# Splitting transfers of 125 partitions as 120 and 5 instead of 112 and 13

**Profile.** The page is one execution under the profiler, slowest core; times in us unless marked ns, Lnnn a source line. Parts: engine busy times, 40 slices in busy tenths (PEclk is TensorE's granted clock), DMA queues, the critical chain, the costliest instruction groups (busy, mean ns, idle before and its releaser), DMA issues.

```text
span 936.3 us, 8822 instructions
## 1 busy us (share of the span) xinstructions
PE 516.8 (55%) x2319; PEld 360.0 (38%) x2320; DVE 617.7 (66%) x1663; ACT 204.9 (22%) x460; POOL 575.7 (61%) x607
## 2 busy tenths in 40 slices
PE   1937766647850475737710483204993388888810
PEld 1927752223320234323400241203783276666610
DVE  3699964698972894779902997992776833333336
ACT  1304001131111210240102102000346243333300
POOL 1067777777777777777777777705600667777710
PEclk9955555765765575555555556556885599999965
DMA  6189210414411414122411441121280023233368
GB/s 158 24 300 380 57 25 23 145 27 143 153 33 27 144 27 159 26 82 90 158 26 27 139 158 28 27 120 25 48 311 28 23 85 96 91 98 97 93 162 257
DMA packets 45891, 96.38 MB, mean 103 GB/s; under 512 B 16739, under 2 KB 30110, under 8 KB 44449
## 3 DMA queue, kind: packets, MB, share of 16 engines
q1 hardware_dynamic: 21135, 64.65, 19.9%
q0 software_dynamic: 20384, 29.24, 12.7%
q10 hardware_dynamic: 4338, 2.12, 0.9%
HBM read 52.56 MB, written 44.36 MB: 104 GB/s over the span
## 4 chain that ended last, share of the span: by engine, by line
POOL 49%; issue 20%; PE 11%; DVE 10%; DMA 7%; ACTq 2%; ACT 1%; SPq 0%; POOLq 0%; DVEq 0%
POOL edge_buf L513 39%; POOL expert_rows L575 5%; DVE edge_buf L1356 3%; DMA xT<-expert_rows 3%; POOL xn_grad L563 3%; POOL zd_rows L528 2%; DMA xn_grad<-xn_table,in_row 2%; PE bank L807 2%; PE bank L977 2%; PE bank L816 2%; PE bank L946 2%; PE bank L992 1%; ACTq L610 1%; PE bank L1041 1%; DVE xT L1529 1%
## 5 line engine op out<-in xcount | busy, mean ns | idle before, releaser
L513 POOL DMA_INDIRECT edge_buf<-zu_table,src_i x416 | 393.8, 947 | 126.8 <-issue 126.8
L889 PE MATMUL bank<-wkv,xT 128*125 128x512 f32 x100 | 79.8, 943 | 84.8 <-DVE hbuf L1246 83.6
L932 PE MATMUL bank<-w_sb,hbuf 128*125 128x256 f32 x100 | 45.2, 598 | 85.0 <-DVE acc L1263 85.0
L1329 DVE TENSOR_TENSOR zd_buf<-bank,edge_buf 128x512 f32<-128x512 f32 (+1 forms) x54 | 33.7, 667 | 84.6 <-DMA edge_buf<-zu_table,src_i 82.7
L1356 DVE TENSOR_TENSOR_SCAN edge_buf<-bank,s_last,edge_buf 128x84 f32<-128x84 f32 (+2 forms) x340 | 85.4, 334 | 0.1
L1567 DVE TENSOR_TENSOR zd_buf<-bank,hbuf 128x256 f32<-128x256 f32 x56 | 23.8, 425 | 79.6 <-PE bank L1051 79.6
L1314 DVE TENSOR_TENSOR_SCAN zd_buf<-bank,z_last,zd_buf 128x84 f32<-128x84 f32 (+1 forms) x256 | 73.3, 367 | 0.0
L575 POOL DMA_INDIRECT expert_rows<-zd_buf,out_row x56 | 57.0, 1018 | 24.0 <-issue 14.8
L563 POOL DMA_INDIRECT xn_grad<-xn_table,in_row x56 | 55.1, 985 | 21.3 <-issue 16.1
L889 PEld LDWEIGHTS bank<-wkv,xT 128*125 128x125 f32 x100 | 25.0, 276 | 109.2 <-DVE hbuf L1246 84.9
L932 PEld LDWEIGHTS bank<-w_sb,hbuf 128*125 128x125 f32 x100 | 26.7, 291 | 95.1 <-DVE acc L1263 87.9
(11 more groups left out here) (343 smaller groups left out, 1059.4 us busy)
## 6 DMA issues: line engine op xcount, KB each, us to landing
zd_rows<-hbuf SPq DMA_DIRECT2D x1, 13312.0 KB, 48.6
edge_states<-edge_buf SPq DMA_DIRECT2D x4, 3024.0 KB, 9.4
zd_buf<-zd_rows SPq DMA_DIRECT2D x4, 2688.0 KB, 9.6
edge_buf<-zu_table,src_i POOLq DMA_INDIRECT x416, 2.4
edge_buf<-expert_rows SPq DMA_DIRECT2D x4, 1120.0 KB
acc<-in_x SPq DMA_DIRECT2D x5, 560.0 KB
xn_table<-edge_buf SPq DMA_DIRECT2D x5, 560.0 KB
out<-acc SPq DMA_DIRECT2D x5, 560.0 KB
```

Source lines behind the costliest of these rows:

```text
L513: gp.indirect_dma_start(out=slot[c % 2][:, j, 0:KR], out_offset=None, in_=zu_dram, in_offset=bass.IndirectOffsetOnAxis(ap=src_i[:, AT[c] + ...
L889: mm(bank[t % 2][0:P, :], xT[:, c, t * P:(t + 1) * P], wkv[:, c, :], start=c == 0, stop=False)
L932: mm(y_psum, hT[:, g % 2, m, u * P:(u + 1) * P], w2_sb[:, m, :], start=m == 0, stop=False)
```

**Starting point.**

| what | before |
|---|---|
| time, median of 3 runs (lowest, highest) | 935.78 us (933.02, 942.44) |
| profiled execution: its own time, span | 938.54 us, 936.3 us |
| VectorE busy | 617.7 us (66%) |
| GpSimd busy | 575.7 us (61%) |
| TensorE matmul busy | 516.8 us (55%) |
| mean DMA rate over the span | 103 GB/s |
| SyncE's queue (q1): packets, data, share of 16 engines | 21135, 64.65 MB, 19.9% |
| chain that ended last: GpSimd, issue, TensorE, VectorE, DMA | 49%, 20%, 11%, 10%, 7% |

**Computes.**

```python
xn = _layernorm(x, axis=-1)
x = x + gnn(xn, U, Dmat, head_w, edge_index) + mix(xn[None], ...)[0]
# gnn: ZU = einsum('nd,kdr->knr', Z, U); zs, zd = ZU[:, src], ZU[:, dst]
#      softmax of (zs*zd).sum(-1)/sqrt(R) over the edges of each dst,
#      weighted segment sum of zs, projection back, gradient step, relu
x = x + moe(_layernorm(x, axis=-1)[None], ...)[0]
# moe: router softmax, top 2 of 8 experts; out = tokens + sum of combine * (gelu(t@w1+b1)@w2+b2)
```

**Modification.** Two constants are changed. All transfers of 125 partitions cut at 120 instead of 112, and the two index loads of 127 full partitions do likewise. The number of transfers, their order, the semaphores and the increments waited for stay.

```diff
-PARTS = ((0, 112), (112, P))
+PARTS = ((0, 120), (120, P))
 PART_INC = 16 * len(PARTS)
...
-        EDGE_PARTS = ((0, 112), (112, FULL))
+        EDGE_PARTS = ((0, 120), (120, FULL))
         EDGE_INC = 16 * (len(EDGE_PARTS) + 1)
```

**Outcome.** Change in run time: +0.75%.

The changed kernel takes 947.69 us (median of 20 runs, 939.37 to 950.24). The kernel before, timed beside it, takes 941.02 us (median of 20 runs, 933.02 to 944.25). The ratio is 1.0075 with a 95% interval of 1.0051 to 1.0098, so the change costs 5 to 9 us. The profiled execution took 947.3 us, with a span of 945.1 us against 936.3 us.

The account below looks back on a forecast made before the run. GpSimd's chain of indirect transfers bounds the kernel, DMA engines the stretches around it. End loads 3.5, last store 0.4, start 1.5 and other stores 0.5 us sum to 5.9: 941.7 from 935.8 us; predicted 941, 934 to 947 in 8 of 10.

Parts of the forecast that it names:

- That the DMA engines are the limit where the change acts: Input loading and end: the sixteen DMA engines limit both, mean share 1.04 at 10 to 15 us, 1.03 at 906 to 910.
- That a transfer's partitions are dealt evenly to as many engines as divide them: All cut transfers, supposed: busiest engine carries 8 rows a group with 112 and 13, 9 with 120 and 5, one resting.
- The loads at the end, 3.5 us: Loading expert rows back, about 31 us from first issue at 896.76 us: an eighth more on the busiest engine, 3.5 us longer.
- The last store, 0.4 us: Last output store, some 4 us after the last additions begin to end: 0.4 us longer.
- The start, 1.5 us: Input loading, about 15 us: adds 1.5 us to the ScalarE wait, a transfer issue of 11.88 us ending at 17.80 us.
- The stores of the projected table and of the normalised rows, 0.5 us: Stores of the projected table and of the normalised rows: together add 0.5 us.
- The sum, 5.9 us, on 935.8 us: Whole kernel: the added terms cost 5.9 us, taking it from 935.8 us to 941.7 us.
- That part of the loss is not paid if the engines share a limit: Start and end: a limit shared by engines, as 218 GB/s at full share allows, would spare part of the loss; unsized.
- That the transfers close up behind the smaller piece and the kernel is faster: Strongest opposite case: transfers cost by their small piece, 5 rows for 13; loads shrink 5% of 46 us, giving 933.5 us.

**Why the prediction was right in its mechanism and missed the range.**

**The main cause is the end, where five engines carry nine partitions of each group in place of eight.** There the expert rows are loaded back in five groups, added and stored. From the first issue of these loads to the end of the span the changed kernel takes 43.6 us against 39.5 us. With the new cut in these loads and the output stores alone it takes 44.3 us, and the kernel is slower by a ratio of 1.003 (1.0007 to 1.0054). The step of the prediction that failed is another: the time of 935.8 us to which it added the loss. Six cuts of the loads at the end were compared, in one profile each:

| loads of a group | engines in use | most partitions on one | groups apart | issue to last additions |
|---|---|---|---|---|
| 112 and 13 (before) | 16 | 8 | 5.8 us | 30.9 us |
| 120 and 5 (changed) | 15 | 9 | 6.6 us | 34.1 us |
| 112, 8 and 5 | 16 | 9 | 6.7 us | 33.1 us |
| 120, five partitions not loaded | 15 | 8 | 5.9 us | 31.5 us |
| 80 and 45 | 16 | 8 | 6.5 us | 34.8 us |
| 90 and 35 | 15 | 11 | 6.9 us | 35.4 us |

The first four rows show that the idle engine by itself costs little, and that loads with a ninth partition on an engine take 2 to 3 us longer. The packet records in the traces show which engines are late. Each transfer ends with one packet of 4 bytes on each engine that it uses. Over the first four groups of the changed kernel, the first of a group's twenty end packets comes 5.7 to 6.0 us after that of the group before, and the last one 6.4 to 7.0 us, so the twenty spread over 1.5 us in the first group and over 4.3 us in the fourth. With the five partitions not loaded the fifteen end packets stay within 1.1 us in every group. So some engines keep the pace of eight partitions while others fall further behind with each group, as they must if the same five engines get the extra partition each time. A ninth partition is not the only way to lose this time: 80 and 45 lose as much with eight, and why is open.

- **That the DMA engines are the limit where the change acts**: right at the end. The DMA share was 1.03 before and 0.94 after, and the groups' distance rose from 5.82 to 6.63 us, a ratio of 1.14 where nine for eight is 1.125.
- **That a transfer's partitions are dealt evenly to as many engines as divide them**: right, and borne out by the packet counts of the pages. SyncE's packets fell from 21135 to 20910 and ScalarE's from 4338 to 4320, exactly nine for each pair of transfers. The other cuts that were run fit too: the cut at 80 and 45 at the end gave 21155 packets, twenty more than the 21135 before, as ten pairs use 31 engines in place of 29; that at 90 and 35 gave 21065, seventy fewer, as they use 22. The Trainium skill, "DMA: Bandwidth & Descriptors", under why a DMA increments its semaphore by 16 and not by 1, states this rule, and that the lowest-numbered engines are taken. The packets agree with the count, and the spread of the end packets, which grows from group to group, agrees with the same engines being taken each time.
- **The loads at the end, 3.5 us**: measured 3.2 us. An eighth of the 31 us that the step names would have been 3.9 us; the prediction gives no reason for the smaller figure.
- **The last store, 0.4 us**: what follows the loads took 0.8 us longer. That the stores' own ninth partition costs this is not shown: with output stores of 120 and 5 behind loads of 120 alone it took 8.8 us, against 8.6 us before and 9.5 us in the changed kernel.
- **The start, 1.5 us**: ScalarE reached its table load at 19.00 us in the changed kernel and at 20.75 us with the new cut in the input loads alone, against 17.56 to 18.28 us in six profiles with the old cut there. Yet the time of the kernel with the new cut in the input loads alone did not rise (ratio 0.998, 0.9956 to 1.0003).
- **The stores of the projected table and of the normalised rows, 0.5 us**: not found. The last projected-table store took 2.17 us for 2.10 us, and the first token gather still waited for VectorE.
- **The sum, 5.9 us, on 935.8 us**: the failed step is this base. The difference was sized about right: 5.9 us is 0.63%, and 0.75% (0.51 to 0.98%) was measured. But 935.78 us was the median of only three runs from 933.02 to 942.44 us, two of which were among the nine of twenty below 940 us. All twenty gave 941.02 us, 5.2 us above the base, and twenty-nine others 941.23 us. So 947.69 us lies 0.7 us above the range's end of 947 us. The range allowed for the size of the loss and not enough for where the median of so widely spread runs lies. That the difference came out near is in part luck: some 2.7 of the 6.7 us between the medians lie outside the end, where the prediction had 2.0 us, and 0.5 us of these were not found.
- **That part of the loss is not paid if the engines share a limit**: it fits one run. With the end cut at 90 and 35, seven engines carry eleven partitions, and in proportion the loads should take 30.9 x 11/8 = 42.5 us; they took 35.4 us, and in one of its windows 195 GB/s were moved at half the share, against 227 GB/s at a share of 0.95. That a shared limit is the reason is argued, not shown.
- **That the transfers close up behind the smaller piece and the kernel is faster**: did not happen.

What stays open: the end explains some 4 us of a loss measured at 5 to 9 us, and the rest was not isolated. The record points to the start for it. The mean granted clock over a whole run of these kernels lies either at 0.67 to 0.69 or at 0.72 to 0.74. The two profiles with the higher mean are the ones in which the matmuls of the projection keep their slow pace to the last; in the six with the lower mean they speed up on the way, at a moment that differs. Among runs with the higher mean, the kernel before has a median of 941.9 us (19 of the 29 runs), the new cut at the end alone 946.6 us (6 runs), in the input loads alone 944.1 us (3 runs), and the changed kernel 949.2 us (10 runs, from another batch). So there the end comes to 4.7 us and the start to 2.2 us, together 6.8 of 7.2 us. Three runs are few, though, and among runs with the lower mean the start alone shows no loss (936.5 us for 938.2 us).

**What to carry to other kernels.**

Count the partitions on the busiest engine, not the engines in use: for a cut a + b, find the largest count up to sixteen that divides each, and add up what the first engines carry in both transfers. Confirm the spread from the queue's packet count before timing anything. The count warns of a loss but does not rule one out: 80 and 45 passes it and lost as much. Where a kernel's runs spread by 1%, put the range on a difference and take the base from many runs.

**What was not expected.**

Cutting the same loads at 80 and 45 leaves at most eight partitions on an engine and all sixteen in use, and still the loads took 34.8 us for 30.9 us, at a DMA share near 1. From one landing to the next, the ten pieces on each engine of an 80-part took 3.3 to 3.5 us and the six of a 45-part 2.9 to 3.2 us: six tenths of the pieces in nine tenths of the time. The 45-part lies in partitions 80 to 124 alone. The Trainium skill, "SBUF — State Buffer", under the DMA port swizzle, states that partitions 64 to 127 reach half of the ports. The slow 45-part would fit this, but the 13 partitions of the old cut lie there too, and no run here moved the same load to other partitions, so it stays open.

The first indirect transfer, which opens GpSimd's long chain, started between 46.9 and 55.5 us in the profiles of six kernels whose start is that of the kernel before. It goes with when eight matmuls of the projection fall from 1.58 to 0.82 us (at 43 us in the profile before, not at all during the projection in that of the changed kernel). The granted clock reads 1.00, the higher level of 2.4 GHz, from 20 to 50 us in both profiles, and the matmuls ran with short waits in both, so the row doesn't tell why they speed up. This shift of up to 8.6 us is as large as the loss under study, and a comparison of two single profiles can mistake one for the other.
